# Sixteen-expert output projections: a different split of the expert sums over DVE, ACT and POOL, and operand parts of all tiles made in the attention stage

## What was changed

- `first_group` now makes three groups of four experts per pair: experts 0 to 3 of tile 0, experts 0 to 3 and 4 to 7 of tile 1 (`Z_FIRST`), into banks 4, 5 and 6 of every pair. ACT weights twelve blocks instead of eight. POOL adds a 512-wide sum for tile 1 in front of its three.
- DVE adds 12 experts of tile 0 and 8 of tile 1, in the order of tiles 0, 1, 0, 1, 0 four times over, 20 a pair. A sum behind one on the same tile waits for that one.
- The five groups that DVE reads lie in banks 0, 1, 2, 3 and 7; a group of the next pair waits for the last sum that reads its bank.
- PE's order of a pair is: two groups, two first groups of the next pair, two groups, the third first group, the fifth group. It is written out for all quads.
- High and low parts of the attention output have buffers for all 16 tiles, `o_hi` and `o_lo`. `o_copy` makes the high part by a second copy from PSUM for each tile. POOL's q loop makes a tile's low part behind a later tile's q. The copies and subtractions in the output stage, and the four copies in the middle of attention, are gone.

```diff
+Z_FIRST = ((0, 0), (1, 0), (1, 1))
+Z_LAST = ((0, 1), (1, 2), (0, 2), (1, 3), (0, 3))
+N_FIRST, N_LAST = len(Z_FIRST), len(Z_LAST)
+Z_BANKS = (0, 1, 2, 3, 7)
+Z_TURNS = (0, 1, 0, 1, 0) * 4
+PER = len(Z_TURNS)
+def z_places():
+    places, first, seen = [], [8 - 4 * (u == 0) for u in range(2)], [0, 0]
+    for u in Z_TURNS:
+        e = first[u] + seen[u]
+        seen[u] += 1
+        places.append((u, e, Z_LAST.index((u, e // 4))))
+    return places
+Z_PLACES = z_places()
+Z_READ = [max(n for n, place in enumerate(Z_PLACES) if place[2] == d) for d in range(N_LAST)]
...
 def build(nc, x, wq, wk, wv, wo, w_re, w_im, bias, w_qkv, w_out, sim, gates, p_q, p_k, p_v, p_o,
...
+        o_hi, o_lo = sb("o_hi", [P, NT * P], F32R), sb("o_lo", [P, NT * P], F32R)
...
-        z_first = f_p[:, 0:2048].rearrange("p (a u n) -> p a u n", a=2, u=2)
-        y_acc = f_p[:, 2048:3072].rearrange("p (v t n) -> p v t n", v=2, t=QUAD)
+        z_first = f_p[:, 0:2 * N_FIRST * 4 * D].rearrange("p (a g n) -> p a g n", a=2, g=N_FIRST)
+        y_acc = f_p[:, 3072:4096].rearrange("p (v t n) -> p v t n", v=2, t=QUAD)
...
             for u in range(2):
...
-            with pool.Fori(0, NT // 2 - 1) as i:
+            def next_q(t, u):
+                pool.wait_ge(sc_ps, t - 1)
+                pool.tensor_copy(q_hi[:, u, :], qT_all[:, bass.ds(t * P, P)]).then_inc(q_hi_set, 1)
+                q_second(t, u)
+            def o_second(t):
+                pool.wait_ge(o_sb, t + 3)
+                at = bass.ds(t * P, P)
+                pool.tensor_tensor(o_lo[:, at], oT_all[:, at], o_hi[:, at].bitcast(F32), ALU.subtract).then_inc(
+                    xc_set, 1)
+            for u in range(2):
+                next_q(u + 2, u)
+            with pool.Fori(1, NT // 2 - 1) as i:
                 for u in range(2):
-                    t = 2 * i + u + 2
-                    pool.wait_ge(sc_ps, t - 1)
-                    pool.tensor_copy(q_hi[:, u, :], qT_all[:, bass.ds(t * P, P)]).then_inc(q_hi_set, 1)
-                    q_second(t, u)
-            done = NT + QUAD
-            for t in range(QUAD):
-                pool.wait_ge(op_hi_set, done + t + 1)
-                op_second(t, t // 2, t % 2)
+                    next_q(2 * i + u + 2, u)
+                    o_second(2 * i + u - 2)
+            for t in range(NT - 4, NT - 1):
+                o_second(t)
...
             def first_sum(pair, a, u, q, v):
...
-                pool.wait_ge(z0_sb, n + 5)
+                pool.wait_ge(z0_sb, N_FIRST * pair + (5, 7)[u])
+                if u == 1:
+                    pool.tensor_tensor(z[:], z[:], z_first[:, a, 2], ALU.add).then_inc(y0_step, 1)
+                    pool.wait_ge(y0_step, 5 * pair + 3)
...
-                pool.wait_ge(y0_step, 2 * n + 1)
+                pool.wait_ge(y0_step, 5 * pair + (1, 4)[u])
...
-                pool.wait_ge(y0_step, 2 * n + 2)
+                pool.wait_ge(y0_step, 5 * pair + (2, 5)[u])
...
                         for u in range(2):
...
-                    for u in range(2):
-                        t = 2 * pair + u
-                        pool.wait_ge(op_hi_set, done + t + QUAD + 1)
-                        op_second((t + QUAD) % NT, a, u)
...
             for u in range(2):
...
+            o_second(NT - 1)
             with pool.Fori(0, NQ // 2 - 1) as i:
                 for v in range(2):
...
-            def group(pair, a, n):
-                for u in range(2):
-                    pe.wait_ge(acc_step, NT + 8 * (pair * 3 + n - 1))
-                    product(bank((2 * (3 * a + n - 1) + u) % 4), a, u, E * W3 + n * 4 * D, 4 * D).then_inc(z_ps, 1)
-            def first_group(pair, a):
+            def product_o(dst, pair, u, at, n):
+                hi, lo = (o[:, (2 * pair + u) * P:(2 * pair + u + 1) * P] for o in (o_hi, o_lo))
+                pe.matmul(dst, hi, w_hi[:, at:at + n], start=True, stop=False)
+                pe.matmul(dst, hi, w_lo[:, at:at + n], start=False, stop=False)
+                return pe.matmul(dst, lo, w_hi[:, at:at + n], start=False, stop=True)
+            def group(pair, a, d):
+                u, n = Z_LAST[d]
+                pe.wait_ge(acc_step, NT + 8 + PER * pair - PER + Z_READ[d] + 1)
+                product_o(bank(Z_BANKS[d]), pair, u, E * W3 + n * 4 * D, 4 * D).then_inc(z_ps, 1)
+            def first_group(pair, a, j):
+                u, n = Z_FIRST[j]
...
-                for u in range(2):
-                    pe.wait_ge(z0_sb, 2 * pair + u + 1)
-                    product(bank(4 + 2 * a + u), a, u, E * W3, 4 * D).then_inc(z0_ps, 1)
+                pe.wait_ge(z0_sb, N_FIRST * pair + j + 2)
+                product_o(bank(4 + j), pair, u, E * W3 + n * 4 * D, 4 * D).then_inc(z0_ps, 1)
...
             def out_quad(q, begin, end):
                 for a in range(2):
...
+                        group(pair, a, 0)
...
-                        first_group(pair + 1, 1 - a)
+                        first_group(pair + 1, 1 - a, 0)
+                        first_group(pair + 1, 1 - a, 1)
...
+                    if not (end and a == 1):
+                        first_group(pair + 1, 1 - a, 2)
+                    group(pair, a, 4)
...
+            group(0, 0, 0)
...
-            first_group(0, 0)
+            pe.wait_ge(o_sb, NT + 1)
+            for j in range(N_FIRST):
+                first_group(0, 0, j)
...
-            with pe.Fori(1, NQ - 1) as q:
-                out_quad(q, False, False)
-            out_quad(NQ - 1, False, True)
+            for q in range(1, NQ):
+                out_quad(q, False, q == NQ - 1)
...
             def o_copy(t, u):
...
+                copy(o_hi[:, bass.ds(t * P, P)], bank(6 + u)[:, 0:P])
...
-            attend(0, NT // 4)
-            for a in range(2):
-                for u in range(2):
-                    copy(op_hi[:, a, u, :], oT_all[:, (2 * a + u) * P:(2 * a + u + 1) * P]).then_inc(op_hi_set, 1)
-            attend(NT // 4, NT // 2 - 1)
+            attend(0, NT // 2 - 1)
...
             def first_weighted(pair, a):
...
-                act.wait_ge(z0_sb, 2 * pair + 4)
+                act.wait_ge(z0_sb, N_FIRST * pair + 1)
...
-                for u in range(2):
-                    act.wait_ge(z0_ps, 2 * pair + u + 1)
+                for j, (u, n) in enumerate(Z_FIRST):
+                    act.wait_ge(z0_ps, N_FIRST * pair + j + 1)
...
                     for e in range(4):
-                        ins = act.activation(z_first[:, a, u, e * D:(e + 1) * D],
-                                             bank(4 + 2 * a + u)[:, e * D:(e + 1) * D], ACT.Copy,
-                                             scale=w_act[:, a, u, e:e + 1])
+                        ins = act.activation(z_first[:, a, j, e * D:(e + 1) * D],
+                                             bank(4 + j)[:, e * D:(e + 1) * D], ACT.Copy,
+                                             scale=w_act[:, a, u, 4 * n + e:4 * n + e + 1])
...
             def out_quad(q):
...
-                    act.wait_ge(z_ps, 6 * (pair + 1))
-                    for u in range(2):
-                        copy(op_hi[:, a, u, :], oT_all[:, bass.ds((2 * pair + 4 + u) % NT * P, P)])\
-                            .then_inc(op_hi_set, 1)
...
             def last_norm(q):
...
-            per = QUAD * (E - 4)
             with dve.Fori(0, NQ // 2) as i:
                 for v in range(2):
...
                     weights(q, NQ)
                     for a in range(2):
-                        for n in range(1, E // 4):
-                            for j in range(4):
-                                for u in range(2):
-                                    t, e = 2 * a + u, 4 * n + j
-                                    k = q * per + a * (per // 2) + 2 * (e - 4) + u
-                                    z = bank((2 * (3 * a + n - 1) + u) % 4)[:, j * D:(j + 1) * D]
-                                    if j == 0:
-                                        dve.wait_ge(z_ps, q * 12 + a * 6 + 2 * (n - 1) + u + 1)
-                                    if e == 4:
-                                        dve.wait_ge(y0_set, q * QUAD + t + 5)
-                                    else:
-                                        dve.wait_ge(acc_step, NT + 8 + k - 1)
-                                    dve.scalar_tensor_tensor(out=y_acc[:, v, t, :], in0=z, scalar=w_cur[:, t, e:e + 1],
-                                                             in1=y_acc[:, v, t, :], op0=ALU.mult, op1=ALU.add)\
-                                       .then_inc(acc_step, 1)
-                    dve.wait_ge(acc_step, NT + 8 + (q + 1) * per)
+                        for n, (u, e, d) in enumerate(Z_PLACES):
+                            t, k = 2 * a + u, (2 * q + a) * PER + n
+                            z = bank(Z_BANKS[d])[:, e % 4 * D:(e % 4 + 1) * D]
+                            if e % 4 == 0:
+                                dve.wait_ge(z_ps, (2 * q + a) * N_LAST + d + 1)
+                            if n < 2:
```

(7 more changed lines are left out.)

## The computation

```python
def moe_proj(p):
    y = jnp.einsum('nc,ech->neh', x, p)
    return jnp.einsum('ne,neh->nh', w, y)      # w: softmax weights over 16 experts
q, k, v = moe_proj(q_proj), moe_proj(k_proj), moe_proj(v_proj)
attn = softmax(q @ k^T / sqrt(128))
o = attn @ v
z = jnp.einsum('ne,nh->enh', w, o)
out = jnp.einsum('enh,ehc->nc', z, o_proj)     # the output projections
x = _layernorm(x + out)
```

## Where the time went without the edit

| what | us |
|---|---|
| median of 3 runs | 792.09 |
| lowest and highest of them | 787.68, 793.01 |
| the profiled execution | 790.18 |
| its span, first to last instruction | 788.3 |
| mean granted TensorE clock | 0.936 |

### Its profile

The page is one execution under the profiler, slowest core; times in us unless marked ns, Lnnn a source line. Parts: engine busy times, 40 slices in busy tenths (PEclk is TensorE's granted clock), DMA queues, the critical chain, the costliest instruction groups (busy, mean ns, idle before and its releaser), DMA issues.

```text
span 788.3 us, 16594 instructions
## 1 busy us (share of the span) xinstructions
PE 668.7 (85%) x5866; PEld 427.5 (54%) x5866; DVE 629.4 (80%) x1128; ACT 439.2 (56%) x953; POOL 147.5 (19%) x285
## 2 busy tenths in 40 slices
PE   7578888888888888899774787699999998998883
PEld 4223333333333333335552565599999997996652
DVE  1699999999999999965544676589999995554996
ACT  3159999999999999985432355111111114554442
POOL 5401000000000000001210156131111122123553
PEclk9669999999999999999976789599999999999998
DMA  6721111111111110004664000000000000000000
GB/s 180 226 44 33 33 32 33 32 33 32 33 32 33 32 32 3 2 3 117 124 175 108 17 6 1 1 1 1 0 1 0 0 0 1 0 0 1 15 15 27
DMA packets 28937, 28.72 MB, mean 36 GB/s; under 512 B 4952, under 2 KB 24920, under 8 KB 28152
## 3 DMA queue, kind: packets, MB, share of 16 engines
q1 hardware_dynamic: 27640, 26.99, 13.7%
q0 software_dynamic: 960, 0.79, 0.4%
q10 hardware_dynamic: 272, 0.07, 0.0%
HBM read 17.74 MB, written 4.98 MB: 29 GB/s over the span
## 4 chain that ended last, share of the span: by engine, by line
PE 54%; ACT 19%; issue 11%; DVE 10%; DMA 3%; POOL 2%; SPq 1%; ACTq 0%; DVEq 0%; POOLq 0%
ACT probs L1303 16%; PE ps_hi L803 13%; PE ps_lo L1134 7%; PE ps_lo L1136 6%; PE ps_lo L1135 6%; PE ps_hi L817 4%; PE ps_hi L1194 2%; DVE probs L1950 2%; DVE mx L1700 1%; PE ps_hi L1185 1%; DVE mx L1617 1%; ACT mrow L1258 1%; PE ps_lo L965 1%; PE ps_lo L1125 1%; PE ps_lo L1176 1%
## 5 line engine op out<-in xcount | busy, mean ns | idle before, releaser
L1617 DVE TENSOR_REDUCE mx<-ps_lo 128x2 f32<-128x1024 f32 x256 | 306.2, 1224 | 7.4 <-PE ps_lo L780 4.1
L1303 ACT ACTIVATE probs<-ps_hi 128x512 f32<-128x512 f32 x512 | 277.9, 597 | 41.4 <-PE ps_hi L803 28.4
L817 PE MATMUL ps_hi<-probs,v_blk 128*32 128x256 f32 x2048 | 164.3, 392 | 6.0 <-ACT mrow L1258 5.8
L803 PE MATMUL ps_hi<-q,k 28*128 28x512 f32 x512 | 129.3, 498 | 29.6 <-ACT probs L1303 14.6
L780 PE MATMUL ps_lo<-k,q 26*128 26x512 f32 x512 | 132.5, 514 | 6.0 <-DVE mx L1617 4.2
L1884 DVE SCALAR_TENSOR_TENSOR tok_cur<-ps_lo,w_cur,tok_cur 128x384 f32<-128x384 f32 x240 | 128.1, 608 | 6.9 <-PE ps_lo L1136 5.6
L803 PEld LDWEIGHTS ps_hi<-q,k 28*128 28x128 f32 x512 | 48.5, 183 | 139.1 <-ACT probs L1303 115.8
L1134 PE MATMUL ps_lo<-w_hi,op_hi 128*128 128x384 f32 (+1 forms) x304 | 108.6, 357 | 17.6 <-DVE probs L1950 10.0
L1135 PE MATMUL ps_lo<-w_lo,op_hi 128*128 128x384 f32 (+1 forms) x304 | 105.9, 348 | 0.0
L1136 PE MATMUL ps_lo<-w_hi,op_lo 128*128 128x384 f32 (+1 forms) x304 | 105.9, 348 | 0.0
L817 PEld LDWEIGHTS ps_hi<-probs,v_blk 128*32 128x32 f32 x2048 | 42.0, 108 | 70.8 <-ACT probs L1303 59.4
(11 more groups left out here) (259 smaller groups left out, 807.6 us busy)
## 6 DMA issues: line engine op xcount, KB each, us to landing
q<-q_parts SPq DMA_DIRECT2D x30, 192.0 KB
k<-k_parts SPq DMA_DIRECT2D x32, 96.0 KB
q_rep<-qk_p SPq DMA_DIRECT2D x24, 128.0 KB, 2.4
q_parts<-qk_hi SPq DMA_DIRECT2D x8, 256.0 KB, 5.3
k_rep<-qk_p SPq DMA_DIRECT2D x24, 64.0 KB, 2.1
xa<-in_L_attn_x SPq DMA_DIRECT2D x4, 256.0 KB, 3.7
q_parts<-qk_lo SPq DMA_DIRECT2D x4, 256.0 KB, 6.1
q<-mrow SPq DMA_DIRECT2D x64, 4.0 KB
```

Source lines behind the costliest of these rows:

```text
L803: mm = pe.matmul(bank(4 + (2 * n + a) % 3), k0[rows, k_at:k_at + P], q0[rows, h * QN:(h + 1) * QN], start=True, stop=True)
L817: mm = pe.matmul(o_bank()[32 * r:32 * r + 32, 0:OW], v_all[:, at:at + 32], probs0[:, n % P_RING, r * OW:(r + 1) * OW], start=(kb == 0), st ...
L1303: act.activation(probs0[:, n % P_RING, a * QN:(a + 1) * QN], bank(4 + (2 * n + a) % 3), ACT.Exp).then_inc(s0_free, 1)
L1617: dve.reduce_max(mx2[:, j % 2, :, i, kh], bank(2 * (m % 2), 2).rearrange("p (a n) -> p a n", a=2), AX_X).then_inc(max0_done, 1)
```

## A guess before measuring

PE was taken to bound attention and DVE the output projections. The terms summed to -4.1 us, taking the median of 792.09 to a forecast of 788.0 us, a gain of 0.5%, with a range of 784.8 to 792.6 us.

## Measured

New time over old: 0.9944, so faster.

The changed kernel has a median of 786.68 us in 20 runs beside 791.66 us of the kernel before on the same chip: ratio 0.9944 [0.9925, 0.9963]. A later series of it gave 0.9946 [0.9918, 0.9975]. The forecast was 788.0 us, a gain of 0.52% or 4.1 us; the interval of the first series says 2.9 to 5.9 us.

What follows compares the result with a forecast made beforehand.

Steps and rivals of the forecast that it cites:

- 32 sums off DVE: Output stage: 20 sums a pair instead of 24 over 8 pairs, 0.2585 us each, all on the path, -8.27 us.
- 24 sums wait for the one in front: Output stage: three sums a pair follow one on the same tile, 0.118 us each, +2.83 us; free-waits rival 0.12.
- DVE's stalls: First three output quads: 0.85 us lost, much of it to late PE; early parts and earlier-freed banks give -0.65 us.
- dearer start: Output stage start: tile 1 ready at 725.75 instead of 724.14, +1.61 us; rival that the start is not lost 0.07.
- odd pairs wait for POOL: Second and fourth quads: POOL readies tile 1 late after a quad's end, 0.2 us each, +0.4; POOL-the-bound rival 0.06.
- third gap: Between output quads: 2.25 us from last sum to next, for statistics and weights; no change was predicted.
- attention, PE: Attention's extra copy and subtraction hidden, PE's output products keep up, cost 0; rival of longer attention 0.11.
- Two bounds: PE bounds attention, busy 20.00 of 20 us; DVE bounds the output projections, busy 12.49 of 12.49 in the last quad.
- The cover that the prediction named: Attention: ACT's extra copy falls into 0.49 us idle ahead of its 512-wide copy; without cover 0.22 to 0.30 a tile.
- the shared port: Output stage: GpSimd and DVE share an SBUF port; if POOL's added 10.9 us blocked DVE, the whole gain would go.

Runs made afterwards that it cites:

- e3: Changed kernel with DVE's sums in order 0, 0, 1, 1, 0 four times over, 64 more same-tile waits; 61.92 us first to last sum instead of 54.47.
- e8: The changed kernel run again, nothing altered; 54.46 us from first to last sum, ratio 0.9946 to the kernel before.
- e1: Kernel before with only the operand parts moved into the attention stage, sums as before; 58.40 us first to last sum against 58.17, ratio 0.9986.
- e2: Kernel before with only the new split of sums, operand parts still made in the output stage; 78.21 us first to last sum, ratio 1.0264.
- e7: e6 with POOL's tile-0 sums of the next odd pair ahead of the root; 52.27 us first to last sum against 53.18, ratio 0.9954 to the kernel before.
- e4: Changed kernel with a second, unused 512-wide POOL add in every pair; 60.87 us first to last sum instead of 54.47, ratio 1.0024 to the kernel before.
- e6: Changed kernel with DVE's output loop written out and pair 0 given four blocks for each tile; 53.18 us first to last sum, ratio 0.9945.

## Looking back

### Why the prediction was right, term by term

| term | predicted us | measured us | by |
|---|---|---|---|
| 32 sums off DVE | -8.27 | -8.27 | spacing still 0.258 where nothing is waited for |
| 24 sums wait for the one in front | +2.83 | +2.84 | spacing 0.377; e3 |
| the sum behind each of them | none | +0.23 | 0.268 instead of 0.258, 24 times |
| DVE's stalls | -0.65 | -0.80 | five distances of 0.34 to 0.55 before, none after |
| dearer start | +1.61 | +1.66 | 3.44 - 1.78 |
| odd pairs wait for POOL | +0.4 | +0.34 | 0.44 and 0.42 against 0.26 |
| third gap | none | +0.29 | 2.54 - 2.25; e8 |
| attention, PE | 0 | 0 | 59.90 against 59.91 us; e1 |
| sum | -4.1 | -3.70 | |

The measured sum is 54.47 - 58.17. The lines above it are read one by one from the distances between the starts of single sums in the two traces and add up to -3.71. The forecast came so near in part by luck: the stalls gave 0.15 more than was credited, which hides most of the 0.23 that the prediction did not have.

- *Two bounds.* Both held: PE 20.00 of 20 us in attention, DVE in the output stage. That DVE was the bound is why one third of the removed 8.3 us came back through DVE's own waits (+2.84) and a fifth through the start.
- *The waits.* Taken from a single row, the statistics behind the last sum, and right within 0.001 us for the sum that waits. Missed was that the sum behind it starts 0.010 us later too, so that a wait costs 0.128.
- *Stalls that go.* Near in size (0.65 credited, 0.80 gone), half wrong in cause. The prediction credited the early parts as well as the banks. e1 has the parts alone and keeps every stall. The new order, in which the five groups are left at different times, goes with the disappearance; it was not separated further.
- *The start and POOL.* Reckoned from single instructions, within 0.06 us each. POOL's timeline at the start shows the four steps that make it up:

```profile
720.59 1.27 POOL L716 TENSOR_TENSOR probs<-probs 128x512 f32<-128x512 f32 x1 [0.27 <-ACT probs L1562]
721.94 0.74 POOL L718 TENSOR_TENSOR probs<-probs 128x256 f32<-128x256 f32 x1
722.76 0.47 POOL L721 TENSOR_TENSOR probs<-probs 128x128 f32<-128x128 f32 x1
723.30 0.46 POOL L723 TENSOR_TENSOR probs<-probs,xb 128x128 f32<-128x128 f32 x1
```

- *Nothing for attention.* Right. The prediction read the copies as 0.22 us apart; four of 0.28 to 0.30 us in 0.90 are 0.20 to 0.21 apart, and in the changed kernel the two copies are 0.18 apart, which changes nothing. The cover that the prediction named shrank but held: in ACT's timeline its idle time ahead of the 512-wide copy is 0.32 us, of 0.49 before.

```profile
685.27 0.28 ACT L1301 ACTIVATE o_hi<-ps_hi 128x128 f32 x1 [1.52 <-PE ps_hi L1224]
685.45 0.27 ACT L1301 ACTIVATE xT<-ps_hi 128x128 f32 x1
686.04 0.60 ACT L1301 ACTIVATE probs<-ps_hi 128x512 f32<-128x512 f32 x1 [0.32 <-PE ps_hi L1215]
```

- *What was missed.* 0.29 us in the third gap. The prediction let the three gaps stand as they were. In the changed kernel POOL has 17 instructions in that quad's window where it is busy 9.91 of 13.43 us, and its last add now runs beside DVE's statistics.

Of the total: the median fell by 0.56% where 0.52% was forecast. The stage explains 3.70 of some 4.4 us (0.0056 x 792); the rest lies within the interval.

### What to carry to other kernels

Price a move between engines on the engine that is the bound, one instruction at a time: the spacing of starts (0.258 us), not the duration (0.34), is what a removed instruction gives, and the spacing behind a wait (0.377, and 0.268 for the next) is what a new order costs. A change that takes work off the bound engine has to be checked for the ring it closes: e2 shows that the same split with the helper's work left in the loop is 2.6% slower than no change. Where totals scatter by more than the gain, measure the stage between two fixed instructions; it repeated to 0.01 us in two executions of the same kernel that took 784.45 and 792.67 us.

### What the runs showed of the hardware that was not expected

**An instruction of DVE of four elements a partition waits for POOL.** The timeline of all engines at the changed kernel's third gap:

```profile
763.01 0.46 POOL L723 TENSOR_TENSOR probs<-probs,xb 128x128 f32<-128x128 f32 x1
763.05 0.44 DVE L1994 TENSOR_SCALAR ve<-mv 128x4 f32<-128x4 f32 x1
```

It takes 0.44 us instead of 0.16 and ends 0.02 us after POOL's add. Such rows came six times in four profiles (this one, e2 three times, e7, e8), each of 0.43 to 0.46 us, and three shorter ones (e7 twice 0.27, e4 0.21) began nearer to the end of POOL's instruction; all nine began while it ran and ended 0.02 to 0.03 us after it. The other 128x4 instructions of these statistics took 0.16 to 0.17. The sums, with one operand in PSUM, are not touched: they keep 0.26 us beside a busy POOL. The Trainium skill ("SBUF — State Buffer", section Who interferes with whom) describes an exclusive lock between certain DVE operations and GpSimd; the trace agrees, and adds that it bites on instructions of four elements a partition. The prediction had weighed the shared port for the sums, where it does not bite, and not for the statistics, where it does.

**PE comes back at half clock after standing still.** Besides e2, the changed kernel has one such place, behind 2.00 us of idle PE (750.21 to 752.21). Its windows there:

```profile
750.00:752.20 2.20, 0.20 (x1) 0.00 (x0) 1.92 (x8) 1.84 (x6) 2.04 (x4) 1.00 0.00 0
753.50:756.50 3.00, 3.00 (x8) 2.34 (x7) 2.96 (x13) 0.55 (x3) 2.16 (x4) 0.50 0.29 87
756.50:760.00 3.50, 3.50 (x16) 2.82 (x15) 3.43 (x14) 2.57 (x11) 1.67 (x3) 1.00 0.00 0
```

Eight matmuls in 3.0 us at 0.50, then 16 in 3.5 at 1.00. Not every such stand is followed by it: in e1 PE is idle for 2.09 us until 755.53, and the clock stays at 1.00:

```profile
755.50:759.00 3.50, 3.07 (x12) 2.23 (x13) 3.50 (x14) 0.25 (x2) 1.82 (x4) 1.00 0.25 75
```

In the changed kernel DVE was not held up by it, since the groups in question were made early enough; in e2, with no such lead, it was.

**One program starts with a longer or a shorter stretch at half clock.** The changed kernel and e8 are one program, and DVE's first sum of the stage starts at 720.36 in one and at 728.59 in the other. The first row is the changed kernel's window from 60 to 80 us, the second e8's:

```profile
60.00:80.00 20.00, 17.85 (x200) 6.31 (x200) 19.60 (x19) 18.40 (x38) 2.08 (x7) 1.00 0.14 32
```

```profile
60.00:80.00 20.00, 20.00 (x140) 6.01 (x136) 13.84 (x14) 13.02 (x26) 3.08 (x9) 0.50 0.14 31
```

In e8 PE had 140 matmul records instead of 200 at a clock of 0.50, before any line that the change touches. The 51st row maximum of the first layer then starts 10.5 us later than in the changed kernel's profile (100.67 against 90.14 us), more than the 8.2 us at DVE's first sum. In the ten profiles the clock is at 0.50 from about 23 to 25 us on, until 50 to 55 us in seven of them, 68 to 69 in e4 and e6 and 82 in e8; DVE's first sum starts at 720.4 to 724.3 in the seven, at 725.7 and 725.2 in e4 and e6, and at 728.6 in e8. Why the lower level lasts longer in some is open.
